# A state-space block on one core: one scan per state in place of four, units moved between turns, other chains for the first and the last group

## The chip, the cores and the metric

The kernel runs on one core of one Trainium2 chip. The metric is the device time of an execution in microseconds. A core has five engines with instruction queues of their own: TensorE (PE), VectorE (DVE), ScalarE (ACT), GpSimd (POOL) and SyncE (SP, here for DMAs). They work side by side and wait for each other through semaphores; each works its own queue in order.

## The reference, cut to what matters

One tower layer in three parts, on 8 sequences, all in float32:

```python
K = 2.0 * einsum('chn,hnl->chl', C * B, exp(log_dA * arange(256))).real   # long-convolution kernels, h
h = concatenate([cls_tok, h], axis=1)            # to the layer below as 8 x 257 rows of 256
# Mamba block, on the layer norm of h; batch = sequence
xz = x @ in_proj_w.T; x_inner, z = split(xz, 2)
xc = silu(causal_conv(x_inner, conv_w) + conv_b) # 512 channels, 4 taps
x_dbl = xc @ x_proj_w.T
dt = softplus(x_dbl[..., :1] @ dt_proj_w.T + dt_proj_b)
dA = exp(dt * A); dBx = dt * Bs * xc             # 16 states n for each channel d
def step(h, inp):                                # over the 257 tokens
    h = dA_t * h + dBx_t
    y_t = einsum('bdn,bn->bd', h, C_t)
y = (ys + D * xc) * silu(z)
o = layernorm(y @ out_proj_w.T + residual) * ln_gamma + ln_beta
h = h + o
# then a mixture of 8 experts, top 2, with a capacity, on layernorm(h): h = h + ffn
```

The recurrence over tokens is what the change is about. Its elements are independent over the 512 channels, the 16 states and the 8 sequences. The first token of every sequence, the class token, is the same for all; the kernel computes its state once, as `h0`.

## The kernel before, in words

The kernel has three blocks. "states" computes the convolution kernels and the class token's row. "mamba" handles the eight sequences, here called groups, one after another. "experts" routes the rows and runs the experts.

In "mamba", a group is one sequence of 256 tokens. Its data lies either channel-major, four chunks (`KD` = 4) of 128 channels by 256 tokens side by side, or token-major, two tiles (`CH` = 2) of 128 tokens by 512 channels. A group takes sixteen turns, one for each state `n`. Each engine's queue is written out by the helper `steps` (L586): in turn n of group g an engine issues its part of `scan` for state n, then its part of `finish` of group g-1, then its part of `project` of group g+1. So three groups are in work at a time. `TURNS` (L567) says in which turn every unit of `finish` and `project` is issued. Group 0's `project` stands alone ahead of the loop, and group 7's `finish` stands alone behind it.

The work of a state n is this. GpSimd makes `bx` (two products of 128x512, token-major, L708). TensorE transposes it to channels (`to_channels`, eight transposes, L1042) into a pair of PSUM banks, `bank[2*(n%2)]` and the next. ScalarE makes `da` = exp(dt*A) (four activations of 256 columns, L801). VectorE scans (L931): four scans of 256 columns, one for each chunk, each with its start value from `h0`, and each half signalled by itself. TensorE transposes the result `hs` back to tokens (`to_time`, L1060) into bank 4 and bank 5, one for each token tile. The product with C and the sum over states follow: for tile 0 always, and for tile 1 in the five states not in `APART`, VectorE accumulates from PSUM into `yt` (`add_of`, L946); for tile 1 in the eleven states in `APART`, ScalarE scales the bank into `cy` (L820) and GpSimd adds it to `yp` (L716). In turn 1 of the following group GpSimd merges `yp` into `yt` (L761).

Order within a turn: VectorE scans state n and then accumulates state n-1. TensorE does `to_time` of n-1 and then `to_channels` of n+1. `to_channels` waits for `bx`, and for the scan that used the same banks two states ago. Four buffers hold `bx` and `da`, two hold `hs`.

`project` brings the next group in: SyncE loads `k_in` (eight DMAs, L630), VectorE takes the statistics and the norm `xn` (L921), TensorE transposes and multiplies (`xin0`, `xin1`, `z0`, `z1`, L1094), the results pass one bank (`P_BANK`), from which ScalarE copies each unit; the next unit's matmuls wait for that copy (`room`). Then come the convolution (a first tap on GpSimd, three on VectorE, L973), SiLU on ScalarE (a table load, L65, ahead of it and one behind), `xd`, `dtv`, the softplus in several operations (`ww` L748, `absv` L982, `relv` L752, `dt` L986), `dtx` (L755), and the transposes of `dtx`. `finish` ends a group: transposes of `yt`, skip and gate (`yg`, L996 and L764), the output projection (L1145), layer norm, the sums `o` and `h1` (three GpSimd operations, L771 to L773), a second norm `xt`, its transposes and the router's logits. The routing part of "experts" begins on VectorE with a maximum (L1340) and an index search (L1343) for each of 17 tiles of logits.

## Time and profile before

| | us |
|---|---|
| median of 3 runs (1064.77 to 1066.77) | 1066.34 |
| the profiled execution's own time | 1066.48 |
| its span, first to last instruction | 1064.7 |
| busy in it: PE, DVE, ACT, POOL | 766.9, 849.0, 506.1, 685.5 |
| first scan of group 0 starts | 156.58 |
| last scan of group 7 starts (its four parts end at 729.1) | 726.47 |
| "experts" begins | 763.4 |
| mean granted clock of TensorE, as a share of full speed | 0.888 |

The page lists for every engine its busy time as a share of the span, in slices of 1/40 too. A share is an average over the three blocks, which have different limits; so the block and, in it, the stretches have to be looked at one by one. In the timeline a row gives the start, the length from the first start to the last end, the engine, the line, the operation with its output and inputs, and how many instructions it joins; in brackets stands the idle time of the engine ahead of it and what released it. The length of one VectorE instruction overlaps the next one's start by a little, so that starts, not lengths, are to be subtracted when a queue is priced.

### The profile page before, as it was taken

The page shows a single profiled execution, that of the slowest core. Times are in us where ns is not written, and L with a number is a line of the kernel's source. Part 1 is how long each engine was busy: PE and PEld are TensorE (multiplying, and loading weights), DVE is VectorE, ACT ScalarE, POOL GpSimd, SP SyncE. Part 2 cuts the span into 40 slices and gives each one's busy share as a digit, 9 for nine tenths or more (in the row PEclk, how much of TensorE's full clock was granted, in tenths as well). Part 3 has the DMA queues.
Part 4 walks back from the last instruction along what each step waited for, and adds up shares of the span by engine and source line. Part 5 has one row for each costly group of instructions (what it writes and reads, how often), then busy time and mean ns, then how long its engine had stood idle before and what let it go on. Part 6 is the DMA issues. An engine that isn't in the chain of part 4 may idle for free. (4 is left out here: it accounts for less than half of the span.)

```text
span 1064.7 us, 18935 instructions
## 1 busy us (share of the span) xinstructions
PE 766.9 (72%) x5998; PEld 687.3 (65%) x5998; DVE 849.0 (80%) x1456; ACT 506.1 (48%) x1140; POOL 685.5 (64%) x734
## 2 busy tenths in 40 slices
PE   0545537777687687687686787764238999999998
PEld 0545326666575575576576666653128999999998
DVE  7996229999999999999999999995496655665652
ACT  2101246766757657557566667651005433344431
POOL 4863145775975865947757758773327577777773
PEclk9995659899998998988998988987558999999999
DMA  4011100000001001001001000000204333424320
GB/s 139 3 39 42 41 0 30 0 2 23 29 1 51 3 0 49 1 10 40 3 10 40 1 30 10 2 21 0 98 23 127 111 100 123 137 86 134 100 66 29
DMA packets 36565, 46.62 MB, mean 44 GB/s; under 512 B 14119, under 2 KB 27325, under 8 KB 36227
## 3 DMA queue, kind: packets, MB, share of 16 engines
q1 hardware_dynamic: 29570, 33.07, 9.6%
q0 software_dynamic: 6912, 12.66, 3.9%
q8 instruction: 27, 0.44, 0.2%
q14 instruction: 56, 0.45, 0.1%
HBM read 33.57 MB, written 11.81 MB: 43 GB/s over the span
## 5 line engine op out<-in xcount | busy, mean ns | idle before, releaser
L931 DVE TENSOR_TENSOR_SCAN hs<-da,h,bank 128x256 f32<-128x256 f32 x512 | 339.4, 724 | 10.6 <-PE bank L1042 8.9
L1060 PE MATMUL bank<-ident,hs 128*128 128x128 f32 x1024 | 157.0, 300 | 104.4 <-DVE yt L946 104.0
L801 ACT ACTIVATE da<-dt,neg_a 128x256 f32<-128x256 f32 x512 | 215.3, 503 | 0.7 <-DVE hs L931 0.4
L1060 PEld LDWEIGHTS bank<-ident,hs 128*128 128x128 f32 x1024 | 126.3, 154 | 133.2 <-DVE hs L931 113.4
L708 POOL TENSOR_SCALAR bx<-dtxt,bc 128x512 f32<-128x512 f32 x256 | 185.2, 738 | 12.8 <-ACT dtxt L886 6.0
L1042 PE MATMUL bank<-ident,bx 128*128 128x128 f32 x1024 | 150.9, 297 | 3.3 <-POOL bx L708 3.2
L1611 PE MATMUL bank<-w2s,hts 128*112 128x256 f32 x1152 | 139.3, 281 | 0.0
L1042 PEld LDWEIGHTS bank<-ident,bx 128*128 128x128 f32 x1024 | 132.5, 156 | 6.1 <-POOL bx L708 3.4
L1611 PEld LDWEIGHTS bank<-w2s,hts 128*112 128x112 f32 x1152 | 135.3, 175 | 0.1
L716 POOL TENSOR_TENSOR yp<-yp,cy 128x512 f32<-128x512 f32 x80 | 102.2, 1278 | 31.1 <-ACT cy L820 30.9
L1596 PE MATMUL bank<-xes,w1s 128*128 128x306 f32 (+1 forms) x768 | 116.3, 312 | 4.4 <-DVE xes L1437 4.4
L1596 PEld LDWEIGHTS bank<-xes,w1s 128*128 128x128 f32 x768 | 115.0, 191 | 4.5 <-issue 4.5
L820 ACT ACTIVATE cy<-bank,bc 128x512 f32<-128x512 f32 x80 | 54.8, 685 | 118.1 <-PE bank L1060 118.1
L946 DVE SCALAR_TENSOR_TENSOR yt<-bank,bc,yt 128x512 f32<-128x512 f32 x152 | 107.9, 727 | 0.3 <-PE bank L1060 0.3
L1458 DVE TENSOR_TENSOR hts<-ht,hts 128x336 fp32r<-128x336 f32 (+1 forms) x128 | 77.2, 634 | 29.1 <-ACT ht L1309 28.3
L1308 ACT ACTIVATE hts<-bank 128x336 fp32r<-128x336 f32 (+1 forms) x128 | 56.3, 440 | 63.9 <-PE bank L1596 56.9
L1094 PE MATMUL bank<-xnt,win 128*128 128x256 f32 x256 | 72.1, 432 | 19.5 <-ACT zs L857 17.0
L1535 POOL DMA_INDIRECT out<-eo,idx x48 | 50.6, 1055 | 52.0 <-DVE eo L1469 45.5
L1469 DVE SCALAR_TENSOR_TENSOR eo<-bank,wslot,acc 112x256 f32<-112x256 f32 x48 | 22.7, 481 | 69.1 <-PE bank L1611 55.0
L1522 POOL DMA_INDIRECT xr<-xt_scr,idx x48 | 52.4, 1091 | 33.0 <-issue 30.8
L1094 PEld LDWEIGHTS bank<-xnt,win 128*128 128x128 f32 x256 | 52.6, 214 | 31.1 <-ACT zs L857 19.1
L973 DVE SCALAR_TENSOR_TENSOR cv<-xin,par,cv 128x256 f32<-128x256 f32 x96 | 62.4, 690 | 10.2 <-POOL cv L742 9.0
(230 smaller groups left out, 1157.8 us busy)
## 6 DMA issues: line engine op xcount, KB each, us to landing
w<-in_c_fc SPq DMA_DIRECT2D x8, 1024.0 KB, 5.3
w<-in_c_proj SPq DMA_DIRECT2D x8, 1024.0 KB, 5.9
k_scr<-k_sb SPq DMA_DIRECT2D x8, 256.0 KB, 2.6
k_in<-k_scr SPq DMA_DIRECT2D x64, 32.0 KB, 2.2
x_res<-xn SPq DMA_DIRECT2D x8, 256.0 KB, 2.3
k_res<-k_in SPq DMA_DIRECT2D x8, 256.0 KB, 2.4
out<-h SPq DMA_DIRECT2D x8, 256.0 KB, 2.2
xt_scr<-xt SPq DMA_DIRECT2D x8, 256.0 KB, 2.2
```

Source lines behind the costliest of these rows:

```text
L708: g_.tensor_scalar(bx[:, n % 4, c, :], dtxt[:, s, c, :], bc[:, s, c, n + 1:n + 2], 1.0, ALU.mult, ALU.mult).then_inc(bx_ready, 1)
L716: g_.tensor_tensor(yp[:, s, :], yp[:, s, :], cy[:, i % 2, :], ALU.add).then_inc(yp_added, 1)
L801: ins = a(da[:, n % 4, k, :], dt[:, s, k, :], ACT.Exp, scale=neg_a[:, k, n:n + 1])
L931: ins = v.tensor_tensor_scan(hs[:, n % 2, k, :], da[:, n % 4, k, :], bank[2 * (n % 2) + k // 2][:, (k % 2) * GT:(k % 2 + 1) * GT], h0[:, k ...
L946: v.scalar_tensor_tensor(yt[:, s, c, :], bank[4 + c][:, :], scale, yt[:, s, c, :], ALU.mult, ALU.add)\
L973: ins = v.scalar_tensor_tensor(cv[:, k, :], xin[:, k, 1 + tap:1 + tap + GT], conv_w[:, k, tap:tap + 1], cv[:, k, :], ALU.mult, ALU.add)
L1042: last = nc.tensor.transpose(b[:, i * GT + c * P:i * GT + (c + 1) * P], bx[:, n % 4, c, k * P:(k + 1) * P], ident[:, :])
L1060: last = nc.tensor.transpose(bank[4 + c][:, k * P:(k + 1) * P], hs[:, n % 2, k, c * P:(c + 1) * P], ident[:, :])
L1094: last = mm(P_BANK[:, i * GT:(i + 1) * GT], win[:, j, cols], xnt[:, j, :], start=(j == 0), stop=(j == KL - 1))
L1458: v.tensor_tensor(hts[:, 1, f, HALVES[h]], ht[:, i % 4, 0:n], hts[:, 0, f, HALVES[h]], ALU.subtract)\
L1596: last = mm(bank[2 + i % 4][:, 0:n], w1s[:, w, j, f * P:(f + 1) * P], xes[:, x, j, HALVES[h]], start=(step == 0), stop=(step == len(produc ...
L1611: product = mm(bank[6 + m % 2][0:SLOT_P, 0:L], hts[:, x, f, m * SLOT_P:(m + 1) * SLOT_P], w2s[:, w, f, :], start=(step == 0), stop=(step = ...
```

## The change

One: the scan. `da` and the PSUM pair of a state each lie as 1024 contiguous columns, so one scan runs over all four chunks. To keep the chunks apart, the first column of each chunk in `da` is zero (set once, ahead of the loop, by GpSimd; ScalarE now writes columns 1 to 255 of each chunk only). Therefore the start state has to come in through the added operand: `edge` = exp(A*dt of the first token) * `h0` is computed for a whole group once (GpSimd `e_in`, ScalarE `e_out`, GpSimd `edge`, 128x64 each) and a small VectorE addition (`start_of`, 128x4) adds it to the first column of each chunk in PSUM, one state ahead. Whole states are signalled, not halves.

```diff
@@ scalar, da_of
-                        if k % 2 == 0:
-                            wait(act, scanned, 2 * (it - 4) + k // 2 + 1)
-                        ins = a(da[:, n % 4, k, :], dt[:, s, k, :], ACT.Exp, scale=neg_a[:, k, n:n + 1])
+                        if k == 0:
+                            wait(act, scanned, it - 3)
+                        ins = a(da[:, n % 4, k, 1:GT], dt[:, s, k, 1:GT], ACT.Exp, scale=neg_a[:, k, n:n + 1])
@@ vector
+                def start_of(g, s, n):
+                    it = g * NS + n
+                    if n == 0:
+                        dve.wait_ge(e_ready, g + 1)
+                    dve.wait_ge(bt_ready, it + 1)
+                    first = bank_pair[n % 2][:, :].rearrange("p (k t) -> p k t", k=KD)[:, :, 0]
+                    v.tensor_tensor(first, first, edge[:, s, :, n], ALU.add).then_inc(started, 1)
 
                 def scan_of(g, s, n):
...
-                        ins = v.tensor_tensor_scan(hs[:, n % 2, k, :], da[:, n % 4, k, :],
-                                                   bank[2 * (n % 2) + k // 2][:, (k % 2) * GT:(k % 2 + 1) * GT],
-                                                   h0[:, k, n:n + 1], ALU.mult, ALU.add)
+                    v.tensor_tensor_scan(hs[:, n % 2, :, :].rearrange("p k t -> p (k t)"), da[:, n % 4, :, :].rearrange("p k t -> p (k t)"),
+                                         bank_pair[n % 2][:, :], 0.0, ALU.mult, ALU.add).then_inc(scanned, 1)
...
                     scan_of(g, s, n)
+                    if n < NS - 1:
+                        start_of(g, s, n + 1)
+                    elif not last:
+                        start_of(g + 1, 1 - s, 0)
@@ tensor, scan
+                    if n < NS - 1:
+                        to_channels(g, s, n + 1)
+                    elif not last:
+                        to_channels(g + 1, 1 - s, 0)
                     if n >= 1:
                         to_time(g, s, n - 1)
                     elif not first:
                         to_time(g - 1, 1 - s, NS - 1)
-                    if n < NS - 1:
-                        to_channels(g, s, n + 1)
-                    elif not last:
-                        to_channels(g + 1, 1 - s, 0)
```

Two: the turns. TensorE's order in a turn becomes `to_channels`, then `to_time`. The gate projections `z0` and `z1` move from turns 4 and 5 to 10 and 11, behind `bc`, with a table load and a load back of their own on ScalarE; the output projection is split over turns 4 and 5, the transposes `ygt1` move to turn 2, and `ln2`, `h1`, the last norm, its transposes and the logits move by one to three turns. `APART` keeps eleven states but other ones, and state 15 is no longer in it.

```diff
-            P_UNITS = "xnt xin0 xin1 z0 z1 xd dtv0 dtv1 bc dtxt0 dtxt1".split()
+            P_UNITS = "xnt xin0 xin1 xd dtv0 dtv1 bc z0 z1 dtxt0 dtxt1".split()
...
-                pool=dict(rstdp=1, tap0=(3, 4), one_u=9, rel=9, dtx=11, merge=1, gate=3, rstd2=6, h1=6, rstd3=7),
-                act=dict(xnt=1, xin=(2, 4), silu=(5, 5), xd=6, dtv=(7, 8), u=8, lnw=9, dtxt=(12, 13), xtt=9, logit=10),
-                dve=dict(stats1=0, xn=1, conv=(3, 4), fix=9, dt=10, yg=(1, 2), o=5, ln2=5, stats3=7, xt=8),
-                pe=dict(xnt=1, inproj=(2, 3, 4, 5), xd=5, dtv=(6, 7), bc=9, dtxt=(12, 13), ygt=(1, 1), out=4, xtt=9, logit=10))
-            APART = (1, 3, 4, 5, 7, 8, 9, 11, 12, 13, 15)
+                pool=dict(rstdp=1, tap0=(3, 4), one_u=10, rel=10, dtx=11, edge=13, merge=1, gate=3, rstd2=6, h1=8, rstd3=9),
+                act=dict(xnt=1, xin=(2, 4), silu=(5, 5), xd=7, dtv=(8, 8), u=9, lnw=10, z=11, edge=12, dtxt=(12, 13), xtt=11, logit=12),
+                dve=dict(stats1=0, xn=1, conv=(3, 4), fix=10, dt=11, yg=(1, 2), o=6, ln2=7, stats3=9, xt=10),
+                pe=dict(xnt=1, inproj=(2, 3, 10, 11), xd=6, dtv=(7, 8), bc=9, dtxt=(12, 13), ygt=(1, 2), out=(4, 5), xtt=11, logit=12))
+            APART = (1, 2, 3, 5, 6, 7, 9, 10, 11, 13, 14)
```

Three: group 0's `project`. The four loads of the second half of `k_in` are issued from ScalarE's queue. Both `z` units are copied without SiLU between the two SiLUs of `xc`; their SiLU comes in turn 1 of the loop, with a table load on each side. The softplus runs in two halves of 512 columns, with its sum and product (`relv`, `dt`, `dtx`) on VectorE instead of GpSimd:

```diff
+                    if n == turn["fix"] and at_front(g):
+                        for kk in range(2):
+                            hk, last = half(kk), kk == 1
+                            dve.wait_ge((one_u_half, one_u_ready)[kk], 1)
+                            ins = v.scalar_tensor_tensor(absv[:, hk, :], ww[:, hk, :], -1.0, uu[:, hk, :], ALU.add, ALU.subtract)
...
+                            v.tensor_tensor(relv[:, hk, :], relv[:, hk, :], absv[:, hk, :], ALU.subtract).then_inc(dve_front, 1)
...
+                            v.tensor_tensor(dt[:, s, hk, :], lw[:, hk, :], relv[:, hk, :], ALU.add).then_inc(dve_front, 1)
...
+                            v.tensor_tensor(dtx[:, hk, :], dt[:, s, hk, :], xc[:, s, hk, :], ALU.mult).then_inc(dve_front, 1)
```

Four: group 7's `finish`. The merge and the gate run on VectorE; the transposes of `yt` go to banks 0 and 1, the output projection to banks 7 and 6 in two parts that follow the halves of the gate; GpSimd adds `ln_beta` and the residual beforehand (into `cv`), so that `h1` is made on VectorE from `(o - mean) * gamma`, then `* rstd +` that sum. The maxima and index searches of the 15 tiles of logits that are ready by then move from "experts" to this place:

```diff
+                def sum_end(g, s):
...
+                    for c in range(CH):
+                        v.scalar_tensor_tensor(o[:, c, :], o[:, c, :], mv[1][:, c, 0:1], ln_bc[:, 0, :], ALU.subtract, ALU.mult)\
+                            .then_inc(end_step, 1)
...
+                        ins = v.scalar_tensor_tensor(h1[:, c, :], o[:, c, :], rstd[1][:, c:c + 1], cv[:, c, :], ALU.mult, ALU.add)
...
+                        early = [*range(2 * (GROUPS - 1)), 16]
+                        if n == turn["yg"][0]:
+                            merge_end(g, s)
+                            gate_end(g, s)
+                            top_of(early)
...
-                for j in range(NT):
+                for j in (14, 15):
                     ins = v.max(top[:, j, :], logits[:, j, :])
```

## Rows read from the trace of the kernel before

**Rows 1.** Busy time, granted clock by stretch: start:end, length, PE, PEld, DVE, ACT, POOL.

```profile
156.00:731.00 575.00, 424.15 (x2732) 360.97 (x2731) 559.44 (x923) 363.74 (x785) 407.29 (x459) 0.91 0.05 16
106.00:156.00 50.00, 20.94 (x65) 13.52 (x66) 9.47 (x20) 15.92 (x30) 10.86 (x13) 0.60 0.08 22
731.00:763.00 32.00, 12.15 (x39) 9.01 (x37) 6.35 (x18) 1.47 (x3) 10.42 (x10) 0.55 0.05 16
```

**Rows 2.** Waits of VectorE, 156 to 731 us: total, times, longest.

```profile
DVE hs L931 <- PE bank L1042: 8.9, 1, 8.9
DVE o L921 <- POOL rstd L698: 8.5, 7, 1.2
```

**Rows 3.** Timeline of VectorE in the middle of the loop.

```profile
373.41 0.75 DVE L912 BATCH_NORM_STATS2 st<-k_in 128x6 f32<-128x256 f32 x2
...
381.49 0.72 DVE L946 SCALAR_TENSOR_TENSOR yt<-bank,bc,yt 128x512 f32<-128x512 f32 x1
...
434.40 2.65 DVE L931 TENSOR_TENSOR_SCAN hs<-da,h,bank 128x256 f32<-128x256 f32 x4
436.97 0.72 DVE L946 SCALAR_TENSOR_TENSOR yt<-bank,bc,yt 128x512 f32<-128x512 f32 x1
437.61 2.65 DVE L931 TENSOR_TENSOR_SCAN hs<-da,h,bank 128x256 f32<-128x256 f32 x4
...
447.90 0.74 DVE L912 BATCH_NORM_STATS2 st<-k_in 128x6 f32<-128x256 f32 x2
```

**Rows 4.** Groups of VectorE's instructions: count | busy us, mean ns | idle before.

```profile
L931 DVE TENSOR_TENSOR_SCAN hs<-da,h,bank 128x256 f32<-128x256 f32 x512 | 339.4, 724 | 10.6 <-PE bank L1042 8.9 <-PE bank L1060 1.8
L1364 DVE TENSOR_TENSOR_SCAN before<-within,entry 128x400 f32<-128x400 f32 x1 | 1.0, 991 | 0.0
L331 DVE TENSOR_TENSOR c_yy<-c_yy,c_zs 128x4 f32<-128x4 f32 x1 | 0.2, 164 | 0.0
```

**Rows 5.** The same groups with shapes kept apart: one line of "states".

```profile
L362 DVE TENSOR_TENSOR bank<-u,bank 128x1024 f32<-128x1024 f32 x13 | 15.9, 1220 | 0.1
L362 DVE TENSOR_TENSOR bank<-u,bank 128x512 f32<-128x512 f32 x5 | 3.4, 690 | 0.1
```

**Rows 6.** Timeline of ScalarE: a table load in the loop.

```profile
403.15 1.28 ACT L65 ACT_TABLE_LOAD   x1
```

**Rows 7.** Timeline of TensorE in the loop.

```profile
381.25 1.46 PE L1042 MATMUL bank<-ident,bx 128*128 128x128 f32 x8
...
437.84 1.07 PE L1060 MATMUL bank<-ident,hs 128*128 128x128 f32 x8 [0.75 <-DVE yt L946]
```

**Rows 8.** The convolution's line: shortest, median and longest in ns.

```profile
L973 DVE SCALAR_TENSOR_TENSOR cv<-xin,par,cv x96: 472/485/1486, 123.1 to 621.5; 128x256 f32<-128x256 f32 x96
```

**Rows 9.** Timeline of all engines ahead of the first scan.

```profile
106.03 5.16 SPq L630 DMA_DIRECT2D k_in<-k_scr  x8
...
146.49 1.23 DVE L986 TENSOR_TENSOR dt<-lw,relv 128x1024 f32<-128x1024 f32 x1 [2.53 <-POOL relv L752]
147.79 2.34 POOL L755 TENSOR_TENSOR dtx<-dt,xc 128x1024 f32<-128x1024 f32 x1 [1.42 <-DVE dt L986]
...
150.28 1.09 PE L1122 MATMUL bank<-ident,dtx 128*128 128x128 f32 x4 [9.22 <-POOL dtx L755]
...
155.42 3.68 PE L1042 MATMUL bank<-ident,bx 128*128 128x128 f32 x16 [2.26 <-POOL bx L708]
156.58 2.66 DVE L931 TENSOR_TENSOR_SCAN hs<-da,h,bank 128x256 f32<-128x256 f32 x4 [8.86 <-PE bank L1042]
```

**Rows 10.** Timeline of all engines behind the last scan.

```profile
729.04 1.38 DVE L946 SCALAR_TENSOR_TENSOR yt<-bank,bc,yt 128x512 f32<-128x512 f32 x2
...
741.84 6.40 PE L1145 MATMUL bank<-wout,yg 128*128 128x256 f32 x16 [3.48 <-POOL yg L764]
...
756.15 0.75 DVE L912 BATCH_NORM_STATS2 st<-h 128x6 f32<-128x256 f32 x2 [4.05 <-POOL h L773]
...
764.23 1.54 DVE L1340 MAX8 top<-logits 128x8 f32<-128x8 f32 x17
...
768.05 0.16 DVE L1343 FIND_INDEX8 topi<-top,logits 128x8 uint32<-128x8 f32 x1
```

269 lines of the change are left out of this document (211 added, 58 removed).

## The prediction

> **What bounds the kernel now.** I read the table of stretches first. The span has four: making the long-convolution kernels (0 to 106 us), the front of the Mamba block up to its first scan (106 to 156), the scan loop (156 to 731), the finish of the last group (731 to 763), then the experts. [rows 1] shows the three that the change touches: in the loop VectorE is busy 559.44 of 575.00 us, TensorE 424.15, GpSimd 407.29, ScalarE 363.74. In the two stretches at the loop's sides VectorE is busy 9.47 of 50 and 6.35 of 32: no engine bounds these, a chain from engine to engine does, and the granted TensorE clock is 0.60 and 0.55 there, so its work runs at about the 1.2 GHz level.
>
> Next, the waits of VectorE in the loop [rows 2]: 8.9 us is the wait for the very first scan, 8.5 us in seven pieces is the wait for GpSimd's inverse root ahead of `ln2`; next to nothing is left. So in the loop the sum of VectorE's instructions is the time, and an instruction taken off it is worth its whole length as long as nobody else becomes late.
>
> The timeline of VectorE [rows 3] gives the price of a state. Four scans of 256 columns start at 434.40 and the accumulate behind them at 436.97: 2.57 us from start to start, 0.642 each, though one lasts 0.724 [rows 4] (ends overlap the next start by 0.08). The accumulate takes 0.64 from start to start (436.97 to 437.61). A turn without anything else is 3.21 us. Sixteen turns with all their other work were 74.5 us in the middle of the loop (the same operation, `stats` of `k_in`, starts at 373.41 and 447.90).
>
> **The scan.** How long is one of 1024 columns? No row has it. An operation's length here is a constant and a slope: 690 ns for 512 and 1220 ns for 1024 columns of the same line, 1.035 ns a column, and the 1024-column one lies across two PSUM banks without a surcharge [rows 5]. The accumulate of 512 columns from PSUM, 0.72 us, leaves a constant of 0.19; with it a scan of 256 columns gives (0.724-0.19)/256 = 2.08 ns a column. The one other scan, 400 columns in SBUF, took 991 ns; with the constant of lines that read and write SBUF beside PSUM in [rows 5] (690-530 = 160 ns) it is 2.08 again. So a column of a scan costs 2.08 ns, and from start to start a 256-column one has 0.642-0.533 = 0.109 us of constant. One scan of 1024 is then 2.13+0.11 = 2.24 us, and a state saves 3x0.109 = 0.33 us. If instead I draw the line straight through the two scans (724 at 256, 991 at 400) it is 1.85 ns a column, 2148 ns for 1024, 2.07 from start to start: a saving of 0.50. I take 2.24, because the two scans differ in where their operands lie.
>
> The new `start_of` adds, once a state, four elements of `edge` into the first columns in PSUM. The nearest row is a 128x4 add of 164 ns [rows 4]; less the 0.08 of overlap 0.08, plus 0.04 for PSUM: 0.12 us; bounds 0.08 and 0.2. It needs the transposes of the next state, which are then a scan old. Net 0.33-0.12 = 0.21 a state, 128 states: **27 us** (bounds: 0.13 and 0.42 a state, 17 and 54 us).
>
> Here the Trainium skill has a say ("DVE: opcode table, instruction layouts, handler registers and perf-mode slots", section 6, datapath and trigger behaviour): the built-in scan program feeds a result back over stages and runs at half the throughput of an ordinary operation. By that rule the scan's slope is twice the 1.035 of [rows 5], 2.07 ns, and the trace's 2.08 agrees; the straight line of 1.85 does not, and the sum would be the 27 us and not 49.
>
> **The other work in the loop.** `ln2` moves from turn 5 to turn 7, behind a whole scan, so the 1.21 us wait of [rows 2] goes in seven groups: 8.5 us. The number of accumulates on VectorE is unchanged (`APART` still has 11 states, 19 adds a group). ScalarE gets two more table loads a group, 1.28 us each [rows 6], and the tiny exponential; it has 211 us idle in the loop, so they cost nothing by themselves. GpSimd gets two tiny products a group.
>
> Where does something become late? TensorE now does `to_channels(n+1)` ahead of `to_time(n-1)`. In a plain turn that is harmless: counted from the end of scan n-1, the new order ends at 1.05+1.05 = 2.1 us, and VectorE wants the result at 3.0 us; TensorE even sat 0.75 us waiting for VectorE's accumulate in the old order [rows 7]. In turn 2 it is not. TensorE enters it only once `xn` of turn 1 is there (behind the same wait in its in-order queue), and in the trace it had done `to_time` when `to_channels` followed at 381.25, while VectorE's accumulate of that result began at 381.49 [rows 3, 7]: no margin. With those 1.46 us of `to_channels` in front, less the half bank that is not waited for, and a scan that ends 0.3 us sooner, VectorE waits about 0.9 us. In turns 10 to 13 the chain `dt` (VectorE, now turn 11), `dtx` (GpSimd, 2.34 us [rows 9]) and the `bx` queued behind it comes a turn later than before, in turns that are a tenth shorter; by an estimate `bx` of state 14 is about 0.7 us late. The gate projection sits in the same turns, with a table load, one unit, TensorE's eight matmuls, the second unit and a load back, all on ScalarE between two `da`; `da` of state 13 comes out up to 0.4 us late. These overlap in part: I take 1.5 us a group, seven groups, **+10.5 us** (bounds 0 and 4 a group). The loop gains 27+8.5-10.5 = 25 us.
>
> One more cost, which the Trainium skill names ("SBUF — State Buffer", section "SBUF: two separate sides"): the port pair that VectorE shares with GpSimd is an exclusive lock, and an operation with two SBUF inputs stands until GpSimd's has ended. The trace agrees: the convolution's step has a median of 485 ns and a maximum of 1486 [rows 8]. By that rule GpSimd's unchanged work in a shorter loop meets them more often: were one in eight of the 96 as long as the longest, that is 12 us now, and a loop shorter by 4% would add half a microsecond; it is not in the sum.
>
> **The front.** The eight loads of `k_in` take 5.16 us to issue on SyncE [rows 9]; four go to ScalarE's queue, so the last is issued about 2.3 us sooner (bounds 0 and 2.6). `xc` of the second half now comes behind both `zs` copies: +0.65. Then, before, `ww`, `absv`, `relv` (GpSimd), `dt` (VectorE), `dtx` (GpSimd) ran whole; [rows 9] has `dt` at 146.49, `dtx` at 147.79 for 2.34, its transposes at 150.28. Now two halves of 512 columns go through four VectorE steps of about 0.68+0.05 (690 ns for 512 columns [rows 5]); by my count the second half begins when `dt` and `dtx` of the first are done, near 143.9, and its four end at 146.8. That is 3.4 us sooner, the 0.65 included. The first scan cannot start on half of its transposes any more: before it began 1.16 us behind them (155.42 to 156.58), now it needs all eight, +1.1, and the start, +0.2. Front: 2.3+3.4-1.3 = **4.4 us**.
>
> **The end.** Counted from 729.04, when the last scan is over [rows 10]. State 15 is no longer in `APART`, so its `cy` on ScalarE and `yp` on GpSimd give way to one accumulate of 0.64, and `merge` runs on VectorE (0.69 for GpSimd's half of 2.34, the ratio of the 1024-column product in [rows 9]): together 2 us sooner. Then all transposes go to two banks, with only the second token tile's four (1.1 us) behind `merge`; the four `yg` (1.75) run in one piece, the gate on VectorE takes 2x0.65 for GpSimd's 2.34, and the output projection, 6.40 us at the low clock, starts behind the first half, near 737 instead of 741.84: 5 us sooner with the 2 counted. Behind it three GpSimd operations of 512 columns (half of 2.34 each, and a little) and the norm ahead of them become four VectorE operations of 0.4, two of them beside the inverse root: 4 us. The last `stats` would begin 9 us before its 756.15. Of 17 maxima and 17 index searches at the start of the expert part (764.23 to 768.21, some 0.22 us a tile) two stay behind the end and 15 move beside the projection and the logits: 15x0.22 = 3.3 us. End: **12.3 us** (bounds 8 and 14). The experts themselves are untouched: 301 us.
>
> **Sum.** 25+4.4+12.3 = 42 us off the profiled execution's 1066.48 (its span of 1064.7 and 1.8 around it), which is 0.14 above the median of the runs: 1025 us.
>
> **The rivals.**
> *A, forecast:* VectorE still sets the loop, with 0 to 2.5 us of new waits a group: 1012 to 1038, middle 1025. Chance 0.60.
> *B, more:* the scan's slope is the straight line's 1.85 ns, or the new waits do not come: 42+22 = 64 us off, 1003. For it the two scan rows alone; against it the equal slopes above. 0.13.
> *C, the loop's gain is eaten:* VectorE no longer sets it; TensorE's in-order queue with its room waits (`z1` waits for ScalarE's copy of `z0`, `logit` for `xtt`) holds VectorE 4 us a group. Then 28 of the 35.5 us are lost, and 7.5+4.4+12.3 = 24 us remain: 1042, and 1050 if nothing of the loop's gain is left. For it: TensorE's 424 us would be 77% of a 550 us loop, and every turn's slack shrinks by 0.2 us. 0.20.
> *D, slower:* the granted clock. In the loop it is 0.91 with 424 us busy [rows 1]; with waits between short bursts of transposes TensorE could be granted less, as in the front's 0.60. It sets the loop when 424x0.91 divided by the clock exceeds 575, so below 0.67; at 0.64 the loop takes 603, +28, less the 16.7 of the ends: 1078. Against it: TensorE's busy share rises with a faster VectorE. 0.05.
> *E:* the edits cancel, within 0.2% of before (2 us, about what the measurement can tell from none). 0.02.
>
> So faster 0.93, the same 0.02, slower 0.05. The range, 1003 to 1046, takes A whole, most of C and the near half of B.
>
> **What would show it.** Scans: 128 of 1024 columns, near 2.32 us each, and 2.24 to the next start; above 2.5 the first term falls, near 2.15 B is right. The `start_of` group: 0.16 to 0.2 us each. VectorE's waits in the loop: the 8.5 us for the inverse root gone, 7 to 14 us new ones on `hs` and `yt`, released by TensorE or ScalarE's `da`; over 25 us is C. A clock below 0.8 in the loop is D. The first scan should start near 152, the last `stats` of `h1` should follow the last scan's end by 18 us instead of 27. Wrong altogether if the loop's turns without other work are not near 3.0 us.

## The result, and the profile after

The changed kernel takes 1084.07 us (median of 4 runs, 1078.85 to 1085.89), the kernel before 1066.26 (4 runs). The ratio is 1.016, with a 95% interval of 1.012 to 1.020: slower, where 1025 us was forecast. The profiled execution took 1085.89 us, its span is 1084.1.

The same table of stretches as [rows 1], for the changed kernel, each stretch cut at its first scan, at the end of its last scan and at the first instruction of the experts: start:end, length, busy time of PE, PEld, DVE, ACT and POOL, granted clock, DMA.

```profile
106.00:150.30 44.30, 20.82 (x73) 14.23 (x74) 12.82 (x27) 18.01 (x38) 9.25 (x16) 0.79 0.09 25
150.30:758.30 608.00, 442.18 (x2717) 380.90 (x2715) 533.16 (x664) 385.87 (x805) 409.23 (x470) 0.86 0.05 15
758.30:783.50 25.20, 12.99 (x44) 9.99 (x44) 14.06 (x72) 1.23 (x3) 4.58 (x7) 0.64 0.06 21
```

The loss is in one stretch. From the first scan to the end of the last one the kernel before needed 572.5 us (156.58 to 729.1, [rows 9, 10]); now it is 608.0, and VectorE, which was busy for 97% of it, is so for 88%. The front and the end are shorter:

```profile
150.31 2.29 DVE L1010 TENSOR_TENSOR_SCAN hs<-da,bank 128x1024 f32<-128x1024 f32 x1
...
756.07 2.27 DVE L1010 TENSOR_TENSOR_SCAN hs<-da,bank 128x1024 f32<-128x1024 f32 x1
...
776.27 0.75 DVE L984 BATCH_NORM_STATS2 st<-h 128x6 f32<-128x256 f32 x2
...
795.72 1.05 DVE L1601 TENSOR_TENSOR rid<-oh,tval 128x864 bf16<-128x864 f32 x1
```

These four rows are from VectorE's timeline. The first scan starts at 150.31 instead of 156.58 [rows 9]: 6.3 us. The last `stats` of `h1` stand 18.0 us behind the end of the last scan, before they stood 27.1 behind it [rows 10]. The row identifiers `rid`, the first operation of the experts that both kernels reach in the same state, follow that scan by 37.4 us, before by 50.5: 13.1 us.

What the instructions of the loop cost, as groups of VectorE (count | busy us, mean ns | idle time ahead of them), to be read beside [rows 4]:

```profile
L1010 DVE TENSOR_TENSOR_SCAN hs<-da,bank 128x1024 f32<-128x1024 f32 x128 | 291.4, 2277 | 9.2 <-ACT da L844 6.4 <-PE bank L1233 2.7
L1022 DVE SCALAR_TENSOR_TENSOR yt<-bank,bc,yt 128x512 f32<-128x512 f32 x150 | 109.4, 743 | 13.1 <-PE bank L1233 12.9
L1003 DVE TENSOR_TENSOR bank<-bank,edge 128x4 f32<-128x4 f32 x128 | 19.7, 154 | 48.6 <-PE bank L1215 48.6
L993 DVE TENSOR_SCALAR o<-o,mv,rstd 128x256 f32<-128x256 f32 x14 | 12.8, 952 | 0.0
```

The scan is as cheap as hoped; the idle time is what is new. VectorE's waits in the loop, to be read beside [rows 2] (total, times, longest):

```profile
DVE bank L1003 <- PE bank L1215: 48.6, 23, 7.8
DVE yt L1022 <- PE bank L1233: 12.9, 27, 0.7
DVE hs L1010 <- ACT da L844: 6.4, 7, 1.6
DVE yg L1169 <- PE bank L1340: 4.4, 6, 1.0
DVE cv L1053 <- POOL cv L762: 3.0, 6, 0.6
DVE hs L1010 <- PE bank L1233: 2.7, 2, 1.4
```

The 8.5 us for the inverse root are gone, and so is almost everything else of [rows 2]. In their place stand 78.0 us, of which 7.8 are the wait for the very first scan. `start_of` (L1003) takes the most: it waits for TensorE's transposes of the next state.

One group of eight, from `stats` to `stats`, is 80.0 us; before it was 74.5 [rows 3]. All waits of VectorE over 0.2 us in it, from its timeline (in brackets the idle time ahead of the instruction and what ended it):

```profile
387.41 0.74 DVE L984 BATCH_NORM_STATS2 st<-k_in 128x6 f32<-128x256 f32 x2
...
395.44 0.17 DVE L1003 TENSOR_TENSOR bank<-bank,edge 128x4 f32<-128x4 f32 x1 [0.30 <-PE bank L1215]
396.29 0.75 DVE L1022 SCALAR_TENSOR_TENSOR yt<-bank,bc,yt 128x512 f32<-128x512 f32 x1 [0.68 <-PE bank L1233]
...
398.00 0.87 DVE L1169 SCALAR_TENSOR_TENSOR yg<-xc,par,bank 128x256 f32<-128x256 f32 x2 [0.96 <-PE bank L1340]
...
402.44 4.47 DVE L1053 SCALAR_TENSOR_TENSOR cv<-xin,par,cv 128x256 f32<-128x256 f32 x6 [0.51 <-POOL cv L762]
...
434.03 0.17 DVE L1003 TENSOR_TENSOR bank<-bank,edge 128x4 f32<-128x4 f32 x1 [2.26 <-PE bank L1215]
434.89 0.75 DVE L1022 SCALAR_TENSOR_TENSOR yt<-bank,bc,yt 128x512 f32<-128x512 f32 x1 [0.68 <-PE bank L1233]
...
452.51 0.17 DVE L1003 TENSOR_TENSOR bank<-bank,edge 128x4 f32<-128x4 f32 x1 [3.25 <-PE bank L1215]
453.15 0.75 DVE L1022 SCALAR_TENSOR_TENSOR yt<-bank,bc,yt 128x512 f32<-128x512 f32 x1 [0.46 <-PE bank L1233]
...
454.51 2.29 DVE L1010 TENSOR_TENSOR_SCAN hs<-da,bank 128x1024 f32<-128x1024 f32 x1 [0.61 <-ACT da L844]
...
467.45 0.74 DVE L984 BATCH_NORM_STATS2 st<-k_in 128x6 f32<-128x256 f32 x2
```

They come to 9.7 us (9.9 with one of 0.19). The rest of the group, 70 us, is VectorE's own work, and that is what the prediction gives for it: 74.5, less 1.2 for the inverse root, less 0.21 in each of 16 states, 69.9. So the work fell as forecast, and three places in a group take back more than it: 1.9 us in turn 2, 3.1 in turn 9, behind what TensorE has in turn 8, and 4.3 in turns 12 and 13, behind what it has in turn 11.

What stands behind the last two is seen on ScalarE and TensorE. First ScalarE, turn 8 and then turns 10 and 11:

```profile
428.86 0.69 ACT L862 ACTIVATE cy<-bank,bc 128x512 f32<-128x512 f32 x1 [1.60 <-PE bank L1233]
429.45 0.47 ACT L924 ACTIVATE absv<-bank,par 128x256 f32<-128x256 f32 x1
...
430.52 0.49 ACT L925 ACTIVATE relv<-bank,par 128x256 f32<-128x256 f32 x1
...
441.32 1.06 ACT L943 ACTIVATE lw<-ww 128x1024 f32<-128x1024 f32 x1 [2.56 <-POOL ww L774]
...
443.88 0.67 ACT L862 ACTIVATE cy<-bank,bc 128x512 f32<-128x512 f32 x1
444.44 0.58 ACT L963 ACTIVATE xtt<-bank 128x512 f32<-128x512 f32 x1
445.04 1.28 ACT L65 ACT_TABLE_LOAD   x1
446.34 0.60 ACT L949 ACTIVATE zs<-bank 128x512 f32<-128x512 f32 x1
```

and TensorE in the same turns:

```profile
431.06 1.13 PE L1281 MATMUL bank<-xdt,dtw 1*128 1x256 f32 x4 [2.32 <-ACT relv L925]
432.12 1.87 PE L1215 MATMUL bank<-ident,bx 128*128 128x128 f32 x8
433.79 1.92 PE L1233 MATMUL bank<-ident,hs 128*128 128x128 f32 x8
...
438.82 1.99 PE L1267 MATMUL bank<-xnt,win 128*128 128x256 f32 x8 [0.97 <-ACT bc L935]
...
446.99 3.78 PE L1267 MATMUL bank<-xnt,win 128*128 128x256 f32 x8 [3.99 <-ACT zs L949]
450.56 1.92 PE L1215 MATMUL bank<-ident,bx 128*128 128x128 f32 x8
```

In turn 8 ScalarE has `cy` of state 7 ahead of its copies of `dtv0`. It can't start until TensorE has done `to_time` of that state, and TensorE in turn stands behind `dtv1`, which needs the bank that those copies free. The next state's transposes (432.12) are behind `dtv1` in the queue, and VectorE's `start_of` (434.03) behind them. In turn 11 it is the copy of `z0`, for which `z1` waits 3.99 us, but ScalarE is late there for another reason. Its `cy` of state 10 waits for nothing; ahead of it the logarithm `lw` of turn 10 stood 2.56 us for GpSimd's `ww` (441.32), and then come `da`, `cy`, `xtt`, the table load and the copy one behind the other. This wait for `ww` is there in six of the seven groups (14.8 us in all); no run here moves `lw` or `ww` by themselves. Behind each of the two waits TensorE works at the lower level of its clock: eight transposes take 1.87 to 1.92 us instead of 1.04, and `z1` 3.78 instead of the 1.99 that the same eight matmuls of `z0` take in turn 10 (438.82).

### The profile page after: what moved, and what is told of

Its sections match the earlier page's. It is cut to its first block and busy times, and to the rows that moved or that the text cites. A ratio compares the mean times of both kernels' runs of the same rounds, so it can differ in the third digit from the quotient of the medians.

```text
span 1084.1 us, 18505 instructions
## 1 busy us (share of the span) xinstructions
PE 788.1 (73%) x5998; PEld 710.7 (66%) x5998; DVE 829.3 (76%) x1212; ACT 530.3 (49%) x1167; POOL 680.3 (63%) x746
## 5 line engine op out<-in xcount | busy, mean ns | idle before, releaser
L1010 DVE TENSOR_TENSOR_SCAN hs<-da,bank 128x1024 f32<-128x1024 f32 x128 | 291.4, 2277 | 9.2 <-ACT da L844 6.4
L1215 PE MATMUL bank<-ident,bx 128*128 128x128 f32 x1024 | 164.4, 313 | 85.4 <-DVE hs L1010 69.7
L844 ACT ACTIVATE da<-dt,neg_a 128x255 f32<-128x255 f32 x512 | 215.9, 500 | 0.2
L1215 PEld LDWEIGHTS bank<-ident,bx 128*128 128x128 f32 x1024 | 136.8, 162 | 112.9 <-POOL bx L728 47.3
L1233 PEld LDWEIGHTS bank<-ident,hs 128*128 128x128 f32 x1024 | 139.3, 161 | 5.5 <-DVE hs L1010 4.0
L1022 DVE SCALAR_TENSOR_TENSOR yt<-bank,bc,yt 128x512 f32<-128x512 f32 x152 | 110.9, 743 | 14.5 <-PE bank L1233 14.1
L1267 PE MATMUL bank<-xnt,win 128*128 128x256 f32 x256 | 76.8, 452 | 35.6 <-ACT zs L949 26.1
L862 ACT ACTIVATE cy<-bank,bc 128x512 f32<-128x512 f32 x80 | 54.5, 682 | 78.2 <-PE bank L1233 77.9
L1267 PEld LDWEIGHTS bank<-xnt,win 128*128 128x128 f32 x256 | 55.5, 228 | 48.9 <-ACT zs L949 27.8
L1053 DVE SCALAR_TENSOR_TENSOR cv<-xin,par,cv 128x256 f32<-128x256 f32 x96 | 64.1, 707 | 11.7 <-POOL cv L762 10.5
L716 POOL TENSOR_SCALAR rstd<-mv 128x2 f32<-128x2 f32 x24 | 4.8, 199 | 105.2 <-DVE mv L989 104.5
```

What stands on the lines that cost most here:

```text
L844: ins = a(da[:, n % 4, k, 1:GT], dt[:, s, k, 1:GT], ACT.Exp, scale=neg_a[:, k, n:n + 1])
L1010: v.tensor_tensor_scan(hs[:, n % 2, :, :].rearrange("p k t -> p (k t)"), da[:, n % 4, :, :].rearrange("p k t -> p (k t)"), bank_pair[n % 2 ...
L1022: v.scalar_tensor_tensor(yt[:, s, c, :], bank[4 + c][:, :], scale, yt[:, s, c, :], ALU.mult, ALU.add)\
L1053: ins = v.scalar_tensor_tensor(cv[:, k, :], xin[:, k, 1 + tap:1 + tap + GT], conv_w[:, k, tap:tap + 1], cv[:, k, :], ALU.mult, ALU.add)
L1215: last = nc.tensor.transpose(bank_pair[n % 2][:, k * GT + c * P:k * GT + (c + 1) * P], bx[:, n % 4, c, k * P:(k + 1) * P], ident[:, :])
L1233: last = nc.tensor.transpose(bank[4 + c][:, k * P:(k + 1) * P], hs[:, n % 2, k, c * P:(c + 1) * P], ident[:, :])
```

## The experiments

The runs of every kernel stand beside runs of the kernel before on the same chip, and the ratio is to those. Differences from the changed kernel (1084.07) are of medians and good to some 3 us. "The loop" is the time from the start of the first scan to the end of the last one in the profiled execution.

### Which part of the move of units costs what

The theory at this point, T1: the new places of the units and the new set `APART` make TensorE's queue late, as described. The rivals: TensorE's new order alone does it, or its lower clock.

**e1_apart**, states 7 and 10 out of `APART`, 8 and 12 in:

```diff
-            APART = (1, 2, 3, 5, 6, 7, 9, 10, 11, 13, 14)
+            APART = (1, 2, 3, 5, 6, 8, 9, 11, 12, 13, 14)
```

> The changed kernel, but APART = (1, 2, 3, 5, 6, 8, 9, 11, 12, 13, 14): states 7 and 10 are no longer in it, 8 and 12 are instead; eleven states as before. Theory 1 (ScalarE comes too late to TensorE's room waits: in turns 8 and 11 its queue has a cy that waits for to_time of the same turn, ahead of the copy that TensorE's dtv1 and z1 wait for): ScalarE runs ahead in these two turns, the waits of TensorE for relv (16.1 us) and zs (26.1 us) fall by more than half, and the time falls by 10 to 25 us from 1084 to 1060-1074. Theory 2 (the order to_channels before to_time is the cause): no change, within 4 us of 1084. Theory 3 (the granted clock): follows theory 1 in sign but only if the clock in the loop rises from 0.86.

Measured 1053.88 us (ratio to before 0.990, 0.988 to 0.993), 30 us less than the changed kernel (27 by the ratios); the loop is 577.0. Two numbers in a tuple turn the verdict round, with the order, the turns and the scan untouched. TensorE's wait for `relv`, 16.1 us in seven pieces, is gone, its wait for `zs` falls from 26.1 to 18.3.

**e2_z_back**, the gate projections in turns 4 and 5 again, with their SiLU between those of `xc`:

```diff
-                pe=dict(..., inproj=(2, 3, 10, 11), ...)
+                pe=dict(..., inproj=(2, 3, 4, 5), ...)
```

> The changed kernel, but the gate projections z0 and z1 back in turns 4 and 5, with their SiLU between those of xc under one table load. Theory 1: the 26.1 us wait of TensorE for zs in turn 11 moves to turn 5; VectorE's wait of 2 to 3.3 us at start_of of state 12 and those for da behind it go, 3.5 to 4.3 us a group, 25 to 30 us in all, less what turn 5 then costs (0 to 2 us a group): 1055 to 1072. Theory 2 (order): within 4 us of 1084. Theory 3 (clock): half of theory 1's gain.

1073.34 (1.009, 1.006 to 1.012): 11 us, just outside what T1 gave. VectorE's `start_of` waits 28.0 us in place of 40.8 (both without the first scan's 7.8), but its waits for `to_time` rise from 12.9 to 18.3.

**e3_turns_back**, all of `TURNS` and the units' order of before, new `APART`, new order on TensorE:

```diff
-                act=dict(xnt=1, xin=(2, 4), silu=(5, 5), xd=7, dtv=(8, 8), u=9, lnw=10, z=11, edge=12, dtxt=(12, 13), xtt=11, logit=12),
+                act=dict(xnt=1, xin=(2, 4), silu=(5, 5), xd=6, dtv=(7, 8), u=8, lnw=9, edge=12, dtxt=(12, 13), xtt=9, logit=10),
```

> The changed kernel with all of TURNS and the order of the units as before the change; the one scan, TensorE's new order, APART and the chains of the first and last group stay. Theory 1 (the new turns are what costs): the loop's waits fall from 80 us to under 35 and the time to 1025-1045. Theory 2 (order): still above 1070, since to_channels stays ahead of to_time. Theory 3 (clock): the clock in the loop goes back from 0.86 to 0.90 or more, with the time of theory 1.

1062.89 (0.997, 0.995 to 0.999): 21 us, and not the 40 to 60. The 16.1 us wait for `relv` is still there: with `dtv0` copied in turn 7, it is `cy` of state 6, also new in `APART`, that stands ahead of it.

**e4_order_back**, only TensorE's order of before (`to_time` first):

```diff
+                    if n >= 1:
+                        to_time(g, s, n - 1)
+                    elif not first:
+                        to_time(g - 1, 1 - s, NS - 1)
                     if n < NS - 1:
                         to_channels(g, s, n + 1)
...
-                    if n >= 1:
-                        to_time(g, s, n - 1)
...
```

> The changed kernel with TensorE's old order in a turn (to_time of n-1, then to_channels of n+1). Theory 1: the start_of waits grow, since to_channels is 1 us later behind a late unit, the yt waits shrink: 1080 to 1095. Theory 2 (order is the cause): 1030 to 1055.

1069.81 (1.005, 1.002 to 1.007): 14 us, between the two theories. The wait for the accumulate's result (12.9 us) vanishes, since `to_time` comes a microsecond sooner, while `start_of` still waits 46.0 (48.6 in the changed kernel, both with the first scan's 7.8).

**e5_apart_order**, e1 and e4 together:

> The changed kernel with e1's APART (7 and 10 out, 8 and 12 in) and TensorE's old order too. After e1 (1054) and e4 (1070): Theory 1 (room waits set by ScalarE's place, the order secondary): if the two edits remove different waits, both gains add, 1054-14 = 1040 (1035 to 1046); the yt waits (7.2 us in e1) go. Theory 2 (both edits remove the same waits): 1052 to 1058, no better than e1.

1059.8 (0.992, 0.988 to 0.995), no gain over e1 alone (0.990). The parts don't add.

**e6_turns_apart**, e3 with before's `APART`, save that state 14 takes the place of 15, which the new end needs:

```diff
-            APART = (1, 2, 3, 5, 6, 7, 9, 10, 11, 13, 14)
+            APART = (1, 3, 4, 5, 7, 8, 9, 11, 12, 13, 14)
```

> One scan, the first and last chains and TensorE's new order of the changed kernel; TURNS and unit order of before; APART = (1, 3, 4, 5, 7, 8, 9, 11, 12, 13, 14), that of before with 15 replaced by 14. Against e3 (1063) only APART differs. Theory 1: state 6 was the one that put a cy ahead of the dtv0 copy in turn 7 (relv wait 16.1 us in e3, as in the changed kernel); it goes, and with it 1.5 to 3 us a group: 1040 to 1052. Rival (TensorE's order alone is what is left): 1060 to 1065.

1050.73 (0.985, 0.983 to 0.988), 12 us better than e3, and the wait for `relv` is gone: in turn 7 no `cy` stands ahead of the copy any more.

**e7_old_schedule**, e6 with TensorE's order of e4: the whole schedule of before, with one scan a state and the new front and end:

> As e6, and TensorE's old order as well: the schedule of before, with the one scan and the first and last chains alone of the change. Theory 1 (the scan's saving is real and only the schedule ate it): 128 x 0.32 = 41 us from the scan, 6 at the front, 12 at the end, less new waits of 0 to 2 us a group: 1066-59+7 = 1007 to 1022. Rival (with VectorE faster, any schedule meets the other engines; the saving of the scan can't be had): 1035 or more.

1044.83 (0.981, 0.976 to 0.987). It beats both kernels, 39 us below the changed one, but is 23 us above the forecast range, where the rival had put it (1035 or more). Its loop is 568.3 us, only 4 less than before: the scans' gain is still not there.

**e8_before_apart**, the kernel before with the new `APART`:

> The kernel before, four scans and all, with one edit: the APART of the changed kernel (1, 2, 3, 5, 6, 7, 9, 10, 11, 13, 14), and what it needs (TensorE's wait at state 0 is for VectorE's accumulate of state 15, GpSimd's flush adds state 14). Theory 1: state 6's cy now stands ahead of the dtv0 copy in turn 7 and TensorE waits for relv there as in e3 (2.3 us a group); VectorE's 3.2 us turns hide part: slower by 4 to 15 us, 1070 to 1080. Rival (APART matters only together with the new turns or the short scan): within 3 us of before, or 1 to 2 us faster from the shorter end.

1068.63 (1.002, 1.000 to 1.004). With four scans a state and the old turns the same set costs 0 to 4 us. So it is not a bad set by itself. With one scan a state and TensorE's new order it costs 12 us (e3 against e6); which of these two makes it dear is not separated.

### Which swap, and is it the order in ScalarE's queue

**e13_no7** and **e14_no10** make one each of the two swaps of e1:

```diff
+            APART = (1, 2, 3, 5, 6, 8, 9, 10, 11, 13, 14)   # e13_no7
+            APART = (1, 2, 3, 5, 6, 7, 9, 11, 12, 13, 14)   # e14_no10
```

> The changed kernel with state 8 in place of state 7 in APART, nothing else (one of the two swaps of e1_apart). T1 (ScalarE's cy of state 7 stands ahead of the dtv0 copy, and dtv1, on which TensorE's queue hangs, waits for that copy): the 3.1 us of waits in turn 8 go in each of the six groups of the loop, 15 to 20 us: 1064 to 1069. T2 (the two places are coupled, the wait is only handed on to turn 11): under 8 us, 1076 or more.

> The changed kernel with state 12 in place of state 10 in APART, nothing else (the other swap of e1_apart). T1 (cy of state 10 and the copies of the heavy turn 11 delay zs0, for which z1 waits in TensorE's queue): the 4.3 us of waits in turn 11 shrink to 1 or so, 18 to 22 us: 1062 to 1066, and together with e13_no7 more than the 30 us of e1_apart, as turn 12 gets an accumulate. T2 (coupled): under 8 us, 1076 or more.

1068.37 (1.002, 1.000 to 1.003) and 1072.82 (1.005, 1.003 to 1.007): 15.7 and 11.3 us, together e1's 27 to 30. The two places cost each for itself; that they are coupled falls. State 10 is worth less than forecast, as `z1` still waits for `z0`'s copy, for 20.4 us in place of 26.1.

**e15_cy_behind** changes nothing but ScalarE's order in turn 8:

```diff
                 def scan(g, s, n, first, last):
...
-                    if n >= 1:
+                    if n == 8 and not last:
+                        pass
+                    elif n >= 1:
                         cy_of(g, s, n - 1)
...
+                        if kk == 0 and not at_front(g):   # behind the dtv0 copies
+                            cy_of(g - 1, 1 - s, 7)
```

> The changed kernel, its APART too, but in turn 8 ScalarE issues cy of state 7 behind the dtv0 copies instead of ahead of them; nothing is added or taken away. T1 (it is the order in ScalarE's queue that holds dtv1): the relv wait of TensorE goes and the time falls by 10 to 20 us, to 1064 to 1074. T2 (turn 8 is late because VectorE has one accumulate less in it, whatever the order): no change, within 4 us of 1084.

1062.63 (0.997, 0.995 to 0.998): 21.4 us from one activation that stands four activations later, on an engine that is idle for 37% of the loop. TensorE's and VectorE's rows for that turn (of a group that begins at 378.92):

```profile
418.02 1.12 PE L1285 MATMUL bank<-xdt,dtw 1*128 1x256 f32 x4
419.14 1.06 PE L1219 MATMUL bank<-ident,bx 128*128 128x128 f32 x8
```

```profile
421.82 0.14 DVE L1007 TENSOR_TENSOR bank<-bank,edge 128x4 f32<-128x4 f32 x1
421.88 1.39 DVE L1026 SCALAR_TENSOR_TENSOR yt<-bank,bc,yt 128x512 f32<-128x512 f32 x2
```

`dtv1` starts without a wait, the eight transposes behind it take 1.06 us, and neither `start_of` nor the accumulates wait: the 3.1 us are gone. So the cause in turn 8 is shown: it is the order in ScalarE's queue, not the amount of work there, and not that VectorE has an accumulate less.

### How much is the clock

**e11_busy8** gives TensorE 12 transposes in turn 8 whose result nobody reads, so that it has work ahead of `dtv1`:

```diff
+                    if n == 8 and not at_end(g):
+                        pe.wait_ge(tu_dve, NTD * (g + 1))
+                        for r in range(3):
+                            for c in range(CH):
+                                for k in range(2):
+                                    nc.tensor.transpose(T_BANK[:, (2 * c + k) * P:(2 * c + k + 1) * P], wout[:, k, c * P:(c + 1) * P], ident[:, :])
```

> The changed kernel with twelve transposes whose result nobody reads, on TensorE in turn 8 between to_time and dtv1, where it waits 2.3 us for ScalarE's relv; they take about 1.3 us and fit into the wait. They only keep TensorE busy. Theory 3 (the granted clock falls in the wait and the eight to_channels behind it run at the lower level, 1.87 for 1.04 us, and eight to_time too): VectorE's 2.3 us wait at start_of in turn 9 shrinks by 0.8 to 1.6 us a group: 1073 to 1079. Theory 1 alone (only the wait counts): 1082 to 1087.

1079.36 (1.011, 1.008 to 1.014). TensorE's timeline in that turn:

```profile
428.17 1.47 PE L1359 MATMUL bank<-ident,wout 128*128 128x128 f32 x12
430.64 1.13 PE L1281 MATMUL bank<-xdt,dtw 1*128 1x256 f32 x4 [1.00 <-ACT relv L925]
431.70 1.09 PE L1215 MATMUL bank<-ident,bx 128*128 128x128 f32 x8
432.63 1.04 PE L1233 MATMUL bank<-ident,hs 128*128 128x128 f32 x8
```

The work for nothing costs nothing, since TensorE would have stood there, and the transposes behind it run at the upper level of the clock, 1.09 and 1.04 us instead of 1.87 and 1.92. In turn 9 itself this is worth much: over groups 1 to 6 VectorE's waits there fall from 17.8 us to 7.6. But in turns 12 and 13 they rise from 25.8 to 31.5, as `start_of` now waits 5.1 us in three of the groups, and only 4.7 us come back in the time, about the size of the scatter, between the two expectations. Taking the wait itself away gives 21.4. So the low clock more than doubles this wait, but it comes with the wait and goes with it. For turn 11 the same was not tried.

### How much is the scan

**e9_scan4_after** and **e10_scan4_old** are the changed kernel and e7 with four scans a state again, everything else kept, `start_of` too, so that their start value is the constant 0.0 and not `h0`:

```diff
-                    v.tensor_tensor_scan(hs[:, n % 2, :, :].rearrange("p k t -> p (k t)"), da[:, n % 4, :, :].rearrange("p k t -> p (k t)"),
-                                         bank_pair[n % 2][:, :], 0.0, ALU.mult, ALU.add).then_inc(scanned, 1)
+                    for k in range(KD):
+                        ins = v.tensor_tensor_scan(hs[:, n % 2, k, :], da[:, n % 4, k, :],
+                                                   bank_pair[n % 2][:, k * GT:(k + 1) * GT], 0.0, ALU.mult, ALU.add)
+                    ins.then_inc(scanned, 1)
```

> The changed kernel with four scans of 256 columns again (start value 0, since edge and the zero columns do the start); everything else of the change stays. VectorE's work in the loop grows by 128 x 0.32 = 41 us. Theory 1 (TensorE's and ScalarE's chains set the pace in turns 2, 8 and 11): a longer scan is partly taken out of the waits: 3 turns of 16 wait, but the others take their 0.33 in full, so plus 25 to 35: 1109 to 1119. Rival (VectorE's waits are everywhere, another engine sets the whole loop): the scan's length hardly matters, 1084 to 1095.

> e7 (the schedule of before, one scan, the new first and last chains; 1045) with four scans again. It gives the one scan's worth under the old schedule. Theory 1: e7 has 21 us of new start_of waits, which a longer scan hides: plus 41-21 = 20 to 30 us, 1065 to 1075; so the scan is worth half of its instruction time. Rival (its worth is the full 41): 1083 to 1090.

1086.25 (1.019, 1.016 to 1.021) and 1052.49 (0.987, 0.985 to 0.989): some 2 and 6 to 8 us slower than with one scan, far less than expected. e9 falls where the rival expectation had it, but not because the scan's length hardly matters: the four scans are not as long as before. The group of scans in e9 says why (count | busy us, mean ns):

```profile
L1011 DVE TENSOR_TENSOR_SCAN hs<-da,bank 128x256 f32<-128x256 f32 x512 | 308.4, 663 | 7.4 <-ACT da L844 4.5 <-PE bank L1235 2.8
```

The same scan of 256 columns took 724 ns with its start value in `h0` [rows 4] and takes 663 with a constant. Four of them are 2.33 us from the first start to `start_of` behind them, where before they were 2.57 to the accumulate, and one scan of 1024 columns is 2.20. So of the 0.37 us that the scans of a state gained, 0.24 came with the start value and 0.13 with the joining; the expectations had put all of it on the joining. (Of the scans before, every second one signals; but the shortest of all 512 is 710 ns and the longest of e9 689, so the signal does not make the difference.) The joining is 16.6 us of work over 128 states, and e9 and e10 show 2 and 6 to 8 of them in the time.

**e12_ln2** moves `ln2`, `h1` and what follows by one turn in e7:

```diff
-                dve=dict(..., ln2=5, stats3=7, xt=8),
+                dve=dict(..., ln2=6, stats3=8, xt=9),
```

> e7 with the norm ln2 one turn after the statistics (turn 6), and h1, the last norm, its transposes and the logits one turn later each. The 8.5 us wait of VectorE for the inverse root (seven times 1.21) goes. If nothing else becomes late 1045-8.5 = 1036 (1034 to 1040); if the moved units meet start_of of states 8 to 11, 1040 to 1046.

1049.87 (0.984, 0.980 to 0.987). The 8.5 us wait for the inverse root goes and nothing is gained. `start_of`'s waits in the loop rise from 21.1 to 27.1 us, and two operations of VectorE, which now meet other work of GpSimd, get longer: fourteen of `ln2` from 5.2 to 7.8 us and fourteen of `xt` from 8.8 to 14.5. Together that is 14.3 us for the 8.5, and the loop is 5.7 longer. A wait taken off VectorE came back in part at TensorE and in part at GpSimd.

### The branch at the end of the loop

e7's groups are 72.6 us long, but 77.9 and 76.5 where the body of the loop ends and begins again. Its trace there, VectorE, TensorE and ScalarE ("issue" is idle time for which no wait is seen):

```profile
364.29 2.29 DVE L1006 TENSOR_TENSOR_SCAN hs<-da,bank 128x1024 f32<-128x1024 f32 x1 [3.19 <-issue]
```

```profile
363.76 1.30 PE L1229 MATMUL bank<-ident,hs 128*128 128x128 f32 x8 [3.61 <-issue]
```

```profile
365.37 3.29 ACT L844 ACTIVATE da<-dt,neg_a 128x255 f32<-128x255 f32 x8 [5.29 <-issue]
```

**e16_unroll** is e7 with the three passes written out, **e17_before_unroll** and **e18_after_unroll** the kernels before and after with the same edit:

```diff
-                with eng.Fori(0, GROUPS // 2 - 1) as i:
+                for i in range(GROUPS // 2 - 1):
```

> e7_old_schedule (1044.8) with the three passes of the loop written out, so that no engine branches back between groups 2 and 3 and groups 4 and 5. T1 (the branch at the end of the loop's body costs each engine some us, which the slower VectorE of before covered): the two groups of 77.9 and 76.5 us become 72.6 to 73.5 like the others, 7 to 9 us less, and 1 or 2 more at the loop's entry: 1034 to 1038. T2 (the stall is in the fetching of the instructions, which a longer straight code doesn't spare): within 3 us of 1045 or more.

> The kernel before with the three passes of the loop written out, nothing else. T1 (the branch stalls the engines by some us, and VectorE of before, being behind the others, covered nearly all of it): its two boundary groups of 75.6 and 75.7 us become 74.5 like the others, 2 to 3 us in all: 1063 to 1065. T2 (writing the loop out makes every group quicker by itself, so that e16_unroll's gain says nothing of the scan): 8 us or more, under 1059.

> The changed kernel with the three passes of the loop written out, nothing else. T1 (its VectorE waits 9 us a group for TensorE's queue, which repeats the same way each group, boundary or not: 80.2, 80.0, 80.1 us): within 3 us of 1084, so the branch is no part of why the prediction failed. T2 (the branch upsets the run-ahead in this kernel too): 6 us or more faster, 1078 or less.

| | median us | ratio to before | loop us | groups in the loop's middle, us |
|---|---|---|---|---|
| before | 1066.26 | 1 | 572.5 | 74.5, at the boundary 75.6 |
| e17, written out | 1060.05 | 0.996 (0.995 to 0.998) | 565.4 | 72.7, one of two 73.5 |
| after | 1084.07 | 1.016 (1.012 to 1.020) | 608.0 | 80.0 |
| e18, written out | 1076.12 | 1.010 (1.007 to 1.013) | 598.6 | 78.4 |
| e7 | 1044.83 | 0.981 (0.976 to 0.987) | 568.3 | 72.6, at the boundary 77.9 |
| e16, written out | 1029.18 | 0.966 (0.963 to 0.969) | 553.1 | 71.6, boundary too |

e16 is the best version measured, 37 us below the kernel before. It gains 15.7 us by the edit, more than expected; the boundary's stalls are gone. The kernel before gains 4 to 6, more than the 2 or 3 expected but well under the 8 that would have made e16 worthless as evidence. About 10 us belong to the faster kernel alone. In e7's loop VectorE's two stalls are 5.8 us, and `start_of`'s waits fall from 21.1 to 14.8 when it is written out. In the kernel before, the boundary costs 1.1 us a time, and VectorE shows no stall there; that VectorE, which was behind the others, covered it is the reading, not shown by a run of its own. For e18 T1 falls: 7 to 8 us come back even there. The changed kernel shows the boundary only faintly (GpSimd idle for 1.2 and 1.5 us without a wait that is seen, and VectorE waiting 1.4 us for TensorE just behind it, at 383.73), but each of its groups is shorter, 78.4 instead of 80.0, not only every second.

The Trainium skill gives a compare-and-branch some 108 ns ("Advanced Engine Details and Errata", section "Control Flow Timing"). The stalls at e7's two boundaries are 2.6 to 5.3 us, and the measurement decides: what ends a pass costs more than the branch instruction. Whether it is the fetching of the code at the loop's head, and why a straight program shortens the groups in between too (1.0 to 1.8 us each), stays open. In the kernel before most of it is seen, and it lies in VectorE's operations, not in stalls: the fourteen `xt` take 13.1 us in the loop form and 7.8 in the straight one, where they meet GpSimd otherwise, 5.3 of the 7.1 us between the two loops.

## Why the prediction was wrong, point by point

The measured path, against the sum: the loop +35.5 us instead of -25, the front -6.3 instead of -4.4, the end up to `rid` -13.1 instead of -12.3, the rest of the experts +3.3 instead of 0. Together +19.4, which is the difference of the spans (1084.1 and 1064.7).

- **What bounds the kernel.** Right: VectorE's sum was the time of the loop. But its condition, "as long as nobody else becomes late", was then taken too lightly. TensorE's queue had little slack, and [rows 7] with its "no margin" in turn 2 said so for one turn; the same look was not taken at the units of turns 8 and 11.
- **The scan, 27 us.** Right in size, and low: 2277 ns each (2.32 forecast), 2.20 to the next start, `start_of` 154 ns on average and 0.05 from start to start when it doesn't wait. A scan and a start are 2.25 us instead of 2.57, 0.32 a state and 41 us in all where 27 were forecast; the accumulate gives back 0.02 (0.66 instead of 0.64 from start to start), and the operations with two SBUF inputs and the norms some more. The slope of twice an ordinary column's, by which rival B was put aside, holds: 2277 less 663 over 768 columns is 2.10 ns. But the reason for the gain was half missed: two thirds of it came with the constant start value (e9).
- **The inverse root, 8.5 us.** Right that it goes; wrong that it is worth its length: in e12 14.3 us of new waits and longer operations stand against the 8.5.
- **Shared port.** Left out of the sum at half a microsecond; too small. `ln2`'s two operations moved beside GpSimd's work and take 952 ns each instead of 411: 7.6 us more in the 14 of them, while `xt`'s 14 fell from 13.1 us in all to 8.4. The Trainium skill ("SBUF — State Buffer", section "SBUF: two separate sides") says that whichever of the two starts first holds the port pair for its whole instruction, where VectorE's is in a two-port mode or has two SBUF inputs. The 952 ns agree with that if `ln2` runs in such a mode, which no run here shows. What counts is then whom an operation meets, not how much of the loop GpSimd fills.
- **The new waits, 1.5 us a group and 10.5 in all: this is the step that failed.** They are 9.7 us in the group shown and 70.2 in the loop (78.0 less the first scan's 7.8); the excess of 60 is nearly the whole miss of 61 us between 1025 and the profiled 1085.89, and the other terms' errors about cancel. Turn 2 was seen and priced at 0.9, and is 1.9. Turns 10 to 13 were seen as well, priced at under 1 us because only the length of the units was counted, and not that `z1` stands in TensorE's queue ahead of the transposes that VectorE needs next, nor that ScalarE comes to these units 2.5 us late from its wait for GpSimd's `ww`: 4.3. Turn 9 was not seen at all: 3.1. "`APART` still has 11 states" was true for VectorE's count, and hid that the states had moved to places where ScalarE's `cy` delays a copy (e15: 21 us; e13, e14: 16 and 11).
- **Rival C** named the mechanism, TensorE's in-order queue with its room waits, and its price was wrong: 4 us a group, with the loop's gain eaten at most. There is no such floor: the same waits go on when the gain is used up, and behind each TensorE is slower (e11). Of 4 us a group the runs showed 9.7. The chance of slower, 0.05, was all on rival D; D did not come (the loop's clock is 0.86), and C, which is what ended slower, had been capped at 1050.
- **The front, 4.4 us:** 6.3, and the surplus is TensorE's clock. Of the four projections (eight matmuls each) two took 3.78 us at the lower level and two 1.99 in the kernel before; in the changed kernel one did (3.67), which is 1.8 us of the 6.3. In e15, with the same front, three did, and its first scan starts at 152.93, 3.7 us sooner than before. With as many at the lower level as before the front would give some 4.5, which is the forecast.
- **The end, 12.3 us:** 13.1 up to `rid`, the `stats` at the 18 us forecast. The rest of the experts, from `rid` to the end of the span, is 288.4 us instead of 285.1; over kernels in which that part is the same it lies between 285.1 and 288.7, so this is scatter that no step stands for.
- **The loop's forecast of -25 was still too high for the best schedule.** e16 against e17, both written out and with the old turns, gains 12.3 us in the loop. A group is 71.6 instead of 72.7: of the some 4 us that a state's 0.26 gives in 16 turns (a plain turn is 2.95 us instead of 3.21), 1.4 go to `start_of`'s waits in turns 11 and 12 and some 1.2 to the convolution, `dt` and the norms, which take longer (the convolution 8.36 us instead of 7.71).

Not settled: how e1's and e4's gains work against each other in single turns, what the wait for `ww` is worth in turn 11, and the loop form's cost inside a pass.
